# Reordering TensorE's work in an attention loop: weighted sums, queries, keys and values

**Profile.** The page is one execution under the profiler, slowest core; times in us unless marked ns, Lnnn a source line. Parts: engine busy times, 40 slices in busy tenths (PEclk is TensorE's granted clock), DMA queues, the critical chain, the costliest instruction groups (busy, mean ns, idle before and its releaser), DMA issues. The chain is left out here.

```text
span 2940.0 us, 56271 instructions
## 1 busy us (share of the span) xinstructions
PE 2577.7 (88%) x19506; PEld 1809.0 (62%) x19506; DVE 2188.9 (74%) x3816; ACT 1148.1 (39%) x1746; POOL 618.1 (21%) x1248
## 2 busy tenths in 40 slices
PE   5899999999999999999999979999998766665999
PEld 3677777777777777777777754444443222224888
DVE  5777777767767676766777767877785999997665
ACT  2333333333333333333333322222222888884332
POOL 3333333333333333333333310000000000000000
PEclk9999999999999999999999979999999999997999
DMA  3000111001110011101111013433432777777997
GB/s 83 32 31 31 35 35 35 27 31 35 35 35 27 31 35 35 35 27 31 35 35 35 23 54 129 143 130 127 143 143 88 247 259 259 259 258 275 335 339 258
DMA packets 142219, 311.08 MB, mean 106 GB/s; under 512 B 19243, under 2 KB 59755, under 8 KB 142187
## 3 DMA queue, kind: packets, MB, share of 16 engines
q1 hardware_dynamic: 116491, 240.41, 24.6%
q10 hardware_dynamic: 25696, 70.27, 6.0%
HBM read 159.62 MB, written 150.99 MB: 106 GB/s over the span
## 5 line engine op out<-in xcount | busy, mean ns | idle before, releaser
L1229 PE MATMUL ps<-R,wh 128*128 (+1 forms) x1536 | 458.9, 380 | 4.2 <-DVE R L1156 4.2
L1482 PE MATMUL ps<-R,wh 128*128 (+1 forms) x768 | 245.3, 382 | 129.7 <-ACT du L1465 115.5
L1229 PE MATMUL ps<-R,wl 128*128 (+1 forms) x768 | 292.1, 380 | 0.0
L1229 PEld LDWEIGHTS ps<-R,wh 128*128 128x128 f16 x1536 | 150.7, 98 | 186.7 <-DVE R L1156 4.3
L1030 PEld LDWEIGHTS ps<-V,expT 128*128 128x128 f32 x2048 | 253.4, 194 | 0.0
L1030 PE MATMUL ps<-V,expT 128*128 128x34 f32 x2048 | 252.9, 269 | 0.0
L1628 PE MATMUL ps<-wh,eh 128*128 128x256 f16 x768 | 210.2, 274 | 30.5 <-DVE el L1609 30.5
L1196 ACT ACTIVATE gs<-ps 128x1024 f32<-128x1024 f32 x96 | 98.2, 1023 | 339.2 <-PE ps L1229 339.2
L1482 PEld LDWEIGHTS ps<-R,wh 128*128 128x128 f16 x768 | 75.1, 98 | 252.5 <-ACT du L1465 108.5
L743 ACT ACTIVATE expT<-ps 128x512 f32<-128x512 f32 x320 | 176.9, 602 | 116.6 <-PE ps L868 90.2
L1628 PE MATMUL ps<-wl,eh 128*128 128x256 f16 x768 | 210.2, 274 | 0.0
(11 more groups left out here) (228 smaller groups left out, 6022.0 us busy)
## 6 DMA issues: line engine op xcount, KB each, us to landing
gate_scratch<-gs ACTq DMA_DIRECT2D x96, 512.0 KB, 3.9
df<-gate_scratch SPq DMA_DIRECT2D x96, 512.0 KB, 4.0
product_scratch<-dp SPq DMA_DIRECT2D x96, 512.0 KB, 2.9
ef<-product_scratch SPq DMA_DIRECT2D x96, 512.0 KB, 6.3
xin<-in_x SPq DMA_DIRECT2D x64, 256.0 KB, 2.6
x_scratch<-x SPq DMA_DIRECT2D x64, 256.0 KB, 2.0
xn_scratch<-xn3T SPq DMA_DIRECT2D x128, 128.0 KB, 1.7
xf<-xn_scratch SPq DMA_DIRECT2D x64, 256.0 KB, 4.1
```

The source lines that it names most:

```text
L1229: last = nc.tensor.matmul(o, lhs[:, w, col:col + P], r[:, part, :], start=(k == 0 and q == 0), stop=(k == KC - 1 and q == 2))
L1482: last = nc.tensor.matmul(o, lhs[:, 1, col:col + P], x3[:, part, :], start=(k == 0 and pas == 0), stop=(k == KC - 1 and pas == 2))
```

**Starting point.**

| what | value |
|---|---|
| time, median of 3 runs | 2944.07 us (2941.1 to 2945.16) |
| the profiled execution's own time | 2941.73 us |
| its span | 2940.0 us |
| TensorE matmuls busy, of the span | 2577.7 us (88%) |
| VectorE busy, of the span | 2188.9 us (74%) |
| ScalarE, GpSimd busy | 1148.1 us (39%), 618.1 us (21%) |
| TensorE busy from 600 to 1200 us, in the attention loop | 547.92 of 600 us, granted clock 0.97 |
| VectorE busy in the same stretch | 423.43 us |

**Task.**

```python
x = x + attn(layernorm(x))            # linear attention, 16 heads of 16
x = x + xattn(layernorm(x), ctx)      # softmax attention over the context, with a mask
x = x + ffn(layernorm(x))             # gated, activations and weights quantised
# attn
q, k, v = split(x @ Wqkv)             # by heads
q, k = relu(q), relu(k)
z = 1 / (einsum(q, k.sum(tokens) + EPS) + EPS)
out = einsum(q, einsum(k, v)) * z     # then out @ Wout + bout
# xattn
attn = softmax(where(mask, (x @ Wq) @ (ctx @ Wk).T * scale, -max))
out = attn @ (ctx @ Wv)               # then out @ Wo
```

**Change tried.** On TensorE, the weighted sums become two calls, one per half of the tokens, with the transposes of xn1 (batch b+2) between them. The queries of the batch after are issued at the end of a body, ahead of the transposes of o2, and no longer at the head of the next one. Keys and values become two calls: the first half of the tokens directly after the transposes of xn2, ahead of the output projection; the second where both were. On VectorE, the normalisation of xn1 comes ahead of the second norm's statistics, and the low part of xn1T right behind these, ahead of the normalisation of xn2. The arithmetic stays the same.

```diff
--- before.py
+++ after.py
@@ -667,11 +667,15 @@
                     dve.wait_ge(g_xb, b + 2)
                     vec.scalar_tensor_tensor(out=x1[1 - par][:], in0=ps[:, 0, :].rearrange("p (t d) -> p t d", t=NT),
                                              scalar=1.0 / (WUP * VUP), in1=xb[:], op0=ALU.mult, op1=ALU.add).then_inc(v_x1, 1)
+                if there(b + 2):
+                    normalise(0, b + 2, xin[par], xn1)
+                if s:
                     dve.wait_ge(v_x1, b + 2)
                     stats(1, b + 1, x1[1 - par])
                     aggregate(1, b + 1)
                 if there(b + 2):
-                    normalise(0, b + 2, xin[par], xn1)
+                    dve.wait_ge(a_xn[0], b + 3)
+                    low(0, xn1T, NUP, v_xl[0])
                 if s:
                     normalise(1, b + 1, x1[1 - par], xn2)
                 if only(b, NB - 1):
@@ -691,9 +695,6 @@
                     ge(dve, p_o2T, b)
                     vec.tensor_tensor(o2[:].rearrange("p t (h i) -> p t h i", h=H), av[:, :, :, 0:HD],
                                       rden[:, :, :, None].broadcast_to([P, NT, H, HD]), ALU.mult).then_inc(v_o2, 1)
-                if there(b + 2):
-                    dve.wait_ge(a_xn[0], b + 3)
-                    low(0, xn1T, NUP, v_xl[0])
                 if only(b, -1):
                     block_scales(2)
                 if only(b, NB - 1):
@@ -908,16 +909,45 @@
                                              start=(i == 0 and j == 0 and k == 0), stop=(i == 1 and k == KC - 1))
                 last.then_inc(s, 1)
 
+            def weighted(b, par, t):
+
+                for g in range(2):
+                    te.matmul(ps[:, 4 + t, g * NG:(g + 1) * NG], expT[:, 0, g, t * P:(t + 1) * P],
+                              V2[par][:, g * HG:(g + 1) * HG].rearrange("p h i -> p (h i)"), start=True, stop=False)
+                    for j in range(NPAIR):
+                        if t == 0 and g == 0 and j > 0:
+                            pe.wait_ge(a_e, NCH5 * b + 2 + j)
+                        c0 = g * NG + j * 2 * (HD + 1)
+                        last = te.matmul(ps[:, 4 + t, c0:c0 + 2 * (HD + 1)], expT[:, 1 + j, g, t * P:(t + 1) * P],
+                                         V1[par][:, g * NPAIR + j].rearrange("p a i -> p (a i)"), start=False, stop=(j == NPAIR - 1))
+                return last
+
+            def keys_values(t):
+
+                for i, j in PASSES:
+                    for k in range(KC):
+                        last = te.matmul(ps[:, 2 * t, :], xn1T[i][:, k, t * P:(t + 1) * P],
+                                         (wah, wal)[j][:, k * 3 * D + D:(k + 1) * 3 * D],
+                                         start=(i == 0 and j == 0 and k == 0), stop=(i == 1 and k == KC - 1))
+                return last
+
+            def first_queries(b):
+
+                pe.wait_ge(a_xn[0], b + 1)
+                ge(pe, v_oTl, b)
+                queries(1, 0, xn1T, v_xl[0], b + 1, p_q)
+
             def body(b, par, h):
                 s, t_ = there(b + 1), there(b)
-                if s:
-                    pe.wait_ge(a_xn[0], b + 2)
-                    ge(pe, v_oTl, b + 1)
-                    queries(1, 0, xn1T, v_xl[0], b + 2, p_q)
                 if t_:
                     pe.wait_ge(v_xn[1], b + 1)
                     ge(pe, v_o2Tl, b)
                     transpose_tiles(3, xn2, p_xn[1])
+                if s:
+                    ge(pe, v_o, b + 1)
+                    ge(pe, a_v1, b + 1)
+                    ge(pe, v_v2, b + 1)
+                    keys_values(0)
                 if there(b - 1):
                     pe.wait_ge(a_o2T, b)
                     project(4, o2T, 5, v_o2Tl, b, p_out)
@@ -942,16 +972,7 @@
                                          start=True, stop=True)
                     last.then_inc(p_cT, 1)
                 if s:
-                    ge(pe, v_o, b + 1)
-                    ge(pe, a_v1, b + 1)
-                    ge(pe, v_v2, b + 1)
-                    for t in range(NT):
-                        for i, j in PASSES:
-                            for k in range(KC):
-                                last = te.matmul(ps[:, 2 * t, :], xn1T[i][:, k, t * P:(t + 1) * P],
-                                                 (wah, wal)[j][:, k * 3 * D + D:(k + 1) * 3 * D],
-                                                 start=(i == 0 and j == 0 and k == 0), stop=(i == 1 and k == KC - 1))
-                    last.then_inc(p_kv, 1)
+                    keys_values(1).then_inc(p_kv, 1)
                 if t_:
                     pe.wait_ge(v_q2l, b + 1)
                     pe.wait_ge(g_kbd, b + 1)
@@ -1019,23 +1040,17 @@
                     pe.wait_ge(v_v2, b + 1)
                     pe.wait_ge(g_one, b + 1)
                     pe.wait_ge(a_e, NCH5 * b + 2)
-                    for t in range(NT):
-                        for g in range(2):
-                            te.matmul(ps[:, 4 + t, g * NG:(g + 1) * NG], expT[:, 0, g, t * P:(t + 1) * P],
-                                      V2[par][:, g * HG:(g + 1) * HG].rearrange("p h i -> p (h i)"), start=True, stop=False)
-                            for j in range(NPAIR):
-                                if t == 0 and g == 0 and j > 0:
-                                    pe.wait_ge(a_e, NCH5 * b + 2 + j)
-                                c0 = g * NG + j * 2 * (HD + 1)
-                                last = te.matmul(ps[:, 4 + t, c0:c0 + 2 * (HD + 1)], expT[:, 1 + j, g, t * P:(t + 1) * P],
-                                                 V1[par][:, g * NPAIR + j].rearrange("p a i -> p (a i)"), start=False, stop=(j == NPAIR - 1))
-                    last.then_inc(p_av, 1)
+                    weighted(b, par, 0)
                 if there(b + 2):
                     pe.wait_ge(v_xn[0], b + 3)
                     ge(pe, v_x1, b + 2)
                     transpose_tiles(0, xn1, p_xn[0])
+                if t_:
+                    weighted(b, par, 1).then_inc(p_av, 1)
                 if only(b, NB - 1):
                     transpose_weights(0)
+                if there(b + 2):
+                    first_queries(b + 2)
                 if t_:
                     pe.wait_ge(v_o2, b + 1)
                     transpose_tiles(3, o2, p_o2T)
@@ -1049,6 +1064,7 @@
             transpose_tiles(0, xn1, p_xn[0])
             pe.wait_ge(v_wa, 1)
             pe.wait_ge(a_mk, 2)
+            first_queries(0)
             bodies(pe, body)
             transpose_weights(2)
 
```

**Forecast.** The prediction took the attention loop, about 25.7 us a batch with in-order TensorE nearly full, as the bound. It added 0.6 + 1.3 = 1.9 us some 62 times: 2944 + 117 = 3061 us, predicting 3060 us, 3020 to 3085 us 8 times in 10.

**Effect.** Change in run time: +3.2%.

The changed kernel takes 3036.45 us (median of 4 runs, 3035.34 to 3042.95), the kernel before, run again beside it, 2942.72 us (2941.1 to 2945.16). The ratio is 1.0322, 95% interval 1.0304 to 1.034: about 94 us slower. The profiled execution took 3042.95 us.

The account below looks back on a forecast made before the run.

Parts of the forecast that it names:

- The main cause: Half of keys and values ahead of the output projection: x2 on VectorE comes 1.35 us later, not absorbed before kvbd.
- The wait for o: TensorE ahead of the transposes of o: the queries put in front cover the 0.71 us wait for VectorE.
- the one uncovered: TensorE ahead of the second norm's transposes: 2.16 us bank 3 chain, of which queries filled 1.3 to 1.5 us, stands unfilled.
- Their sum, 0.6 us: Second norm's transposes: 1.3 us later for the queries, 0.7 us earlier for the wait removed, about 0.6 us late.
- the split of the weighted sums: TensorE, first norm: it only moves that norm's transposes and their copies earlier; none of that was waited for.
- The sum of 117 us: Whole attention loop: 0.6 + 1.3 = 1.9 us a batch, some 62 times, about 117 us slower.
- The way to the faster side: Slack hides o2T's copies and x2's chain; only 0.71 us is won, 62 times: 2900 us; faster by over 0.2%: 0.05.

**Why the prediction was right, and where it was not.**

**The measured 94 us.** The main cause was forecast: half of the keys and values, put on TensorE ahead of the output projection, makes x2 (x behind the context attention, formed on VectorE from that projection) later, and nothing absorbs the delay. It makes x2 1.29 us later in each of some 60 bodies, and from x2 to the kvbd product (the linear attention's key-value sums times its queries, once in each turn of the loop) it is 7.68 us before and 7.69 us after, so the loop closes 1.29 us later. With keys and values whole again, and all else changed, the kernel took 2948.57 us; with this split as the only edit of the kernel before, 3008.53 us. The delay was forecast at 1.35 us and measured 1.29 us. This step was right in mechanism and nearly in size. It rests on TensorE's order: the projection began at 923.21 us, behind the first half at 921.91 us, though its input o2T was complete at 921.30 us and VectorE stood idle for its result. The Trainium skill, "TensorE: Matmul & The Clock Gate", Part 2, says that matmuls stay in program order and only weight loads are pulled ahead; the order of the matmuls in the trace agrees.

**The wait for o, and the one uncovered.** Forecast: the 0.71 us that TensorE waited ahead of the transposes of o (the context attention's output) vanish, and with the queries gone forward the chain through PSUM bank 3 (copy of o's transpose o2T, its low part, then the second norm's transposes) stands bare. Both are in the trace after: no wait for o, and 1.50 us for o2T where it was 0.20 us. But the chain itself is no longer than before: from o's transposes to the second norm's it is 2.16 us in both kernels.

**Their sum, 0.6 us, was too large and put on the wrong move.** The second norm's transposes start 0.39 us later behind the kvbd product (16.31 us instead of 15.92 us). The prediction said that the split of the weighted sums only moves transposes and copies earlier, with nothing waiting for it, and charged the delay to the queries: 1.3 us for them less the 0.7 us of the wait. That step failed. The first norm's transposes, put between the halves, push the last weighted sum back (917.14 us instead of 916.75 us in bodies whose kvbd products both start at 905.14 us), VectorE waits for that sum in both kernels, and o, its transposes and o2T follow from it: o's transposes start 0.39 us later behind kvbd (14.15 us instead of 13.76 us). They do so too when only the halves and VectorE's new order are left of the change. The same 0.47 us of transposes, taken out of the wait for o, made it 1.18 us, and the queries just fitted in it. With the queries put back and the rest kept, the kernel took 3038.67 us at the same spacing of 27.37 us: beside the split of keys and values, moving the queries costs nothing and gains nothing. What they would have cost without the halves, in a wait of 0.71 us, no run shows.

**The sum of 117 us against 94 us.** 1.9 us a body should have been 1.70 us (27.46 less 25.76 us, the usual bodies, which ran at or near the full clock), 102 us over 60 bodies. And the prediction left TensorE's clock out. In the kernel before, 20 of 60 bodies were 1.29 us longer at a granted clock of 0.94 (in one of them 24.88 us of TensorE's work instead of 23.39 us); in the changed kernel 6 were 2.04 us longer at 0.91. That gives back 20 x 1.29 - 6 x 2.04 = 13.5 us. Together 89 us over these 60 bodies; the first three bodies add 8.3 us, so 97 us from the first kvbd product to the last in the two profiled executions, whose times differ by 101 us (the medians by 94 us). That the clock's share was no larger was luck: in the kernel with only the halves and VectorE's order left, it was worth 1.15 us in each body (27.31 us, against 26.16 us with the queries moved too).

**The way to the faster side** needed slack behind o2T and x2. There is none behind x2: the third norm follows it by 2.90 us in both kernels.

**What to carry to other kernels.**

When work is moved into a full in-order engine to fill a wait, look for what stands behind it in the list, and whether that feeds a chain on another engine that closes the loop. The same half of keys and values cost 1.29 us a body ahead of the output projection and nothing at full clock 2 us earlier, where TensorE stood idle anyway; yet that kernel took 2973.33 us, 25 us more than with keys and values whole, because 29 of its 60 bodies were longer at a lowered clock. And a wait that vanishes from one row is won only if the chain through it gets shorter; here the queries filled one of two waits of the same 2.16 us chain.

**What the runs showed of the hardware that was not expected.**

TensorE's clock decides more than one of these moves. In the kernel with the weighted sums in halves and VectorE's new order as all that was left of the change, TensorE waited 1.18 us for o, and in the body traced in stretches of 1 us the granted clock fell from 1.00 to 0.50 in that wait and stayed there through about 3 us of o's transposes and queries, at full work, before it rose; all 60 bodies had a mean granted clock of 0.94, and 27.3 us a body. With the queries moved into that wait, the same kernel (keys and values whole) showed no longer body among 60 and a granted clock of 1.00 from 160 to 1650 us, 26.16 us a body: 2948.57 us instead of 3013.54 us. So the queries' move, worth nothing next to the split of keys and values, was worth 65 us without it, and what it saved was clock. Yet a wait of 1.18 us does not always bring the fall: with the queries back and keys and values split, the same wait stood in the timeline and 54 of 60 bodies kept the shorter spacing. Nor does the fall always come in a wait: in one of the six longer bodies of the changed kernel it came between 958 and 959 us, where TensorE was busy throughout, behind a wait of 1.66 us that had ended at 956.98 us, and the clock was 0.50 in every stretch of 1 us from 959 to 965 us. Why the fall comes in some of these kernels' bodies and not in others was not settled.

The granted clock was 1.00 or 0.50 in the stretches of 1 us shown, with values between only where it changed. The Trainium skill, "TensorE: Matmul & The Clock Gate", Part 1, "What's actually happening", states two levels, 1.2 and 2.4 GHz; the rows agree with that, as 0.50 and 1.00 of full speed.
